# A reordered drain, an input row centred without its scale, and two convolution chunks moved across the round's end

**Trace summary.** The page is one execution under the profiler, slowest core; times in us unless marked ns, Lnnn a source line. Parts: engine busy times, 40 slices in busy tenths (PEclk is TensorE's granted clock), DMA queues, the critical chain, the costliest instruction groups (busy, mean ns, idle before and its releaser), DMA issues. The chain is left out here.

```text
span 395.7 us, 8099 instructions
## 1 busy us (share of the span) xinstructions
PE 294.3 (74%) x2228; PEld 248.4 (63%) x2228; DVE 357.1 (90%) x1838; ACT 272.6 (69%) x630; POOL 228.3 (58%) x376
## 2 busy tenths in 40 slices
PE   1656555978878796978788787969797887868694
PEld 0335343866757594857677575848586675758583
DVE  6998989899999999999999999999999999945673
ACT  4798777868586777777685968686776868463244
POOL 7586565446667655757476676665575676525000
PEclk9967585798999899999989999998989899977999
DMA  7574202002020302011020302030210300000001
GB/s 212 113 229 131 65 0 65 2 8 59 0 66 1 80 0 79 1 43 37 7 71 2 78 3 79 1 79 0 47 34 2 90 2 2 15 0 2 13 15 40
DMA packets 26760, 17.56 MB, mean 44 GB/s; under 512 B 3621, under 2 KB 26713, under 8 KB 26716
## 3 DMA queue, kind: packets, MB, share of 16 engines
q1 hardware_dynamic: 26716, 17.05, 16.0%
HBM read 14.95 MB, written 2.10 MB: 43 GB/s over the span
## 5 line engine op out<-in xcount | busy, mean ns | idle before, releaser
L1219 DVE MATCH_REPLACE8 wk<-top,wk 128x154 f32<-128x154 f32 x384 | 112.7, 304 | 0.0
L1213 DVE MAX8 top<-wk 128x8 f32<-128x154 f32 x384 | 94.5, 303 | 0.0
L683 PE MATMUL ps_a<-hid,diag 128*128 128x128 f32 x648 | 87.2, 283 | 0.0
L683 PEld LDWEIGHTS ps_a<-hid,diag 128*128 128x128 f32 x648 | 81.0, 192 | 1.2 <-issue 0.2
L619 PE MATMUL ps_s<-kbd,qT 128*128 128x308 f32 x124 | 50.6, 542 | 18.1 <-ACT ex L933 15.9
L933 ACT ACTIVATE ex<-ps_s,negmax 128x154 f32<-128x154 f32 x124 | 46.6, 400 | 0.4 <-DVE negmax L1203 0.3
L467 POOL TENSOR_TENSOR z<-th,yrow 128x1024 f32<-128x1024 f32 x13 | 30.7, 2359 | 23.7 <-ACT th L1014 23.7
L619 PEld LDWEIGHTS ps_s<-kbd,qT 128*128 128x128 f32 x124 | 25.7, 229 | 29.5 <-ACT ex L933 20.1
L1219 DVE MATCH_REPLACE8 wk<-top,wt 128x154 f32<-128x154 f32 x128 | 37.1, 303 | 0.0
L451 POOL TENSOR_TENSOR hid<-hraw,dqrow 128x1024 f32<-128x1024 f32 x15 | 35.5, 2364 | 0.7 <-ACT dqrow L1055 0.7
L443 POOL TENSOR_TENSOR ex<-ex,keep 128x512 f32<-128x512 f32 x30 | 34.9, 1164 | 0.0
(11 more groups left out here) (168 smaller groups left out, 704.5 us busy)
## 6 DMA issues: line engine op xcount, KB each, us to landing
wt<-in_fside_Bx8xSxS_dram SPq DMA_DIRECT2D x15, 616.0 KB, 4.6
out_dram<-res SPq DMA_DIRECT2D x16, 128.0 KB, 4.4
xs<-in_x_dram SPq DMA_DIRECT2D x1, 1536.0 KB, 9.4
hid<-in_L_ffn_w_dram SPq DMA_DIRECT2D x1, 1024.0 KB, 8.0
hid<-in_L_ffn_w_dram SPq DMA_DIRECT2D x2, 512.0 KB, 5.2
wt<-in_fside_Bx8xSxS_dram SPq DMA_DIRECT2D x2, 308.0 KB, 3.4
xs<-in_x_dram SPq DMA_DIRECT2D x2, 128.0 KB, 3.2
ctx_main<-in_ctx_dram SPq DMA_DIRECT2D x2, 128.0 KB
```

Of the source, the lines that this page charges most:

```text
L683: mm = pe.matmul(y_ps(s)[:, c], diag[:, c, k], hid[:, c, ds(col + k, P)], start=False, stop=(k == 2))
L1213: found[h] = step(dve.max(top8[:, h], src[:, u, h]))
L1219: ins = dve.match_replace(wk[:, u, h], top8[:, h], src[:, u, h], KNOCKED)
```

**Starting point.**

| | value |
|---|---|
| time, median of 3 | 398.21 us |
| profiled execution, its own time | 397.55 us |
| profiled execution, span | 395.7 us |
| DVE busy | 357.1 us (90%) |
| PE busy | 294.3 us (74%) |
| ScalarE (ACT) busy | 272.6 us (69%) |
| GpSimd (POOL) busy | 228.3 us (58%) |
| mean granted PE clock | 0.909 |

**Reference program.**

```python
# x: (2, 1024, 256); ctx: (2, 154, 256); fside: (2, 8, 1024, 154); 16 tiles of 128 rows
x = x + tanh(g_xattn) * xattn(layernorm(x), ctx, ctx, fside)   # softmax, times top-32-of-fside mask,
                                                               # renormalised, times v, layer norm, gamma/beta
x = x + tanh(g_ffn) * ffn(layernorm(x))

def act_quant(x):
    scale = 127.0 / clip(max(abs(x), -1), 1e-05)
    return clip(round(x * scale), -128, 127) / scale

def ffn(x):                       # w1, w2 ternary: round(w / mean|w|) in -1..1
    h = act_quant(x) @ wq1.T      # 256 -> 1024
    h = depthwise_conv1d(h, conv_w, conv_b)   # 3 taps along the sequence
    h = silu(h)
    return act_quant(h) @ wq2.T   # 1024 -> 256
```

**Change tried.** Four things are changed.

1. **Centred x1.** `xn` was `(x1 - mean) * rstd`, and is now `mean - x1`; `rstd` goes into the floor of the scale and into the factor put back on the diagonal, both on POOL.
2. **Output scale.** The products `dq1` and `dq2` leave DVE in the steady rounds; `dq2` is a POOL instruction now.
3. **Steady round on PE.** Chunks 6 and 7 of a tile's convolution move: chunk 6 behind the round's last instruction (the first product and the scale row), chunk 7 into the next round, between the two groups of turned attention weights.
4. **Drain.** The masking of tile 15's weights (`keep_top`) moves into DVE's last round; `silu` and `rescale_hid` of tiles 12 and 14 go to DVE from POOL; the quantisation of tile 12 moves behind that of tile 15's input; tile 13's convolution is all on PE, with its last column's third tap added apart (`edge_column`); for tiles 14 and 15 ACT does the centre tap of four chunks and DVE the side taps, in SBUF; the last tiles' PSUM places change and their last stages are done in halves.

The diff, cut:

```diff
 # POOL
+            def floor_of_x(t):
+                pool.wait_ge(rstd_done[2], t + 1)
+                pool.tensor_scalar(floor1[:], vareps[:, 2:3], rstd[:, 2:3], CLIP, ALU.mult,
+                                   ALU.mult).then_inc(floor_done, 1)
+                pool.wait_ge(wscale_done, 2)
+                pool.tensor_scalar(back1[:], rstd[:, 2:3], wmean[:, 0:1], -1.0, ALU.mult,
+                                   ALU.mult).then_inc(back_done, 1)
+            def scale_of_output(s, u):
+                pool.wait_ge(dq_ready, s + 1)
...
+                pool.tensor_tensor(dq2[:, u:u + 1], ramax2[:], wmean[:, 1:2], ALU.mult).then_inc(dq2_done, 1)
             def drain():
-                twice_silu(NT - 4)
+                add_output(NT - 5, (NT - 5) % 2)
                 make_rstd(NT - 1, 1)
-                rescale_hid(NT - 2)
                 make_rstd(NT - 1, 2)
-                add_output(NT - LAG_OUT - 1, (NT - LAG_OUT - 1) % 2)
+                floor_of_x(NT - 1)
                 scale_diagonal(NT - 1)
+                add_output(NT - 4, 0)
+                add_output(NT - 3, 1)
 # PE
             def attention(t, v, i=None):
                 exT_turn(t, v, 0)
...
+                if i is not None and live(i - LAG_OUT):
+                    convolve(i - LAG_OUT, range(HC - 1, HC))
                 if i is not None and live(i):
                     scores(i, 1)
                 exT_turn(t, v, 1)
...
                 if live(y):
-                    convolve(y, range(HALF, HC))
+                    convolve(y, range(HALF, HC if i == NT - 1 else HC - 2))
...
-                if live(t) and not (peeled and t == NT - 2):
+                if live(t) and not last:
                     first_product(t)
                     scale_row(t)
+                if live(y) and not last:
+                    convolve(y, range(HC - 2, HC - 1))
             def drain():
-                attention(t, v)
+                scale_row(NT - 2)
+                last_exT_turn(v, 0)
                 first_product(NT - 2)
-                scale_row(NT - 2)
+                last_exT_turn(v, 1)
+                pe.wait_ge(o_used, t)
+                pe.wait_ge(h2_scaled, t - LAG_OUT + 1)
+                attend(t, 0)
+                attend(t, 1)
                 turn_z(NT - 4)
-                convolve(NT - 3, range(HALF, HC - 2))
-                turn_zi(NT - 4)
-                convolve(NT - 3, range(HC - 2, HC))
+                convolve(NT - 3, range(3, HC))
+                convolve(NT - 2, range(HALF, HALF + 1), False)
                 turn_xi(t, NT - 4, 0)
                 scale_row(t)
                 first_product(t)
+                convolve(NT - 2, range(HALF + 1, HALF + 2), False)
+                convolve(NT - 1, range(HALF, HC))
+                convolve(NT - 2, range(HALF + 2, HC))
+                turn_zi(NT - 4)
+                turn_z(NT - 3)
                 second_product(NT - 4, NT)
-                convolve(NT - 2, range(HALF, HC - 2))
-                turn_z(NT - 3)
-                convolve(NT - 2, range(HC - 2, HC))
-                convolve(NT - 1, range(HALF))
...
 # ACT
-            def normalise(t):
-                act.wait_ge(shift_done[2], t + 1)
+            def centre_x(t):
+                act.wait_ge(rstd_in[2], t + 1)
...
-                act.activation(xn[:], xs[:, ds(t, 1)].rearrange("p a d -> p (a d)"), ACT.Identity, scale=rstd[:, 2:3],
-                               bias=mshift[:, 2:3]).then_inc(xn_done, 1)
+                act.activation(xn[:], xs[:, ds(t, 1)].rearrange("p a d -> p (a d)"), ACT.Identity, scale=-1.0,
+                               bias=mv[:, 2, 0:1]).then_inc(xn_done, 1)
 # DVE
-                a = step(dve.tensor_scalar(ramax1[:], amax1[:], CLIP, 1.0 / 127.0, ALU.max, ALU.mult))
...
-                dve.tensor_scalar(dq1[:], amax1[:], CLIP, wmean[:, 0:1], ALU.max, ALU.mult).then_inc(dq_done, 1)
+                dve.tensor_scalar(ramax1[:], amax1[:], floor1[:, 0:1], -1.0 / 127.0, ALU.max,
+                                  ALU.mult).then_inc(dq_done, 1)
...
-                b = step(dve.tensor_scalar(dq2[:, u:u + 1], amax2[:], 2.0 * CLIP, wmean[:, 1:2], ALU.max, ALU.mult))
             def drain():
-                keep_top(t, v, 0)
-                keep_top(t, v, 1)
+                silu(NT - 4)
+                rescale_hid(NT - 2)
                 attention_out(t, v)
-                dq = quantise_mid(NT - 4, 0)
                 attention_add(t)
                 a = result_stats(t)
                 spread(2, a)
                 quantise_in(t)
-                taps(NT - 3)
-                rescale_hid(t)
+                quantise_mid(NT - 4)
+                edge_column(NT - 3, slice(0, 3))
+                side_taps(NT - 2, 0)
+                rescale_hid(t, slice(HALF, HC))
+                rescale_hid(t, slice(0, HALF))
                 silu(NT - 3)
-                dq3 = quantise_mid(NT - 3, 1)
-                taps(NT - 2)
-                output(NT - 4, 0, dq)
-                silu(NT - 2)
-                last_silu(0)
-                dq = quantise_mid(NT - 2, 0)
-                last_silu(1)
-                output(NT - 3, 1, dq3)
-                dve.wait_ge(dve_step, dq)
-                dq_last = quantise_mid(NT - 1, 1)
-                output(NT - 2, 0, dq)
-                output(NT - 1, 1, dq_last)
+                side_taps(NT - 2, 2)
+                side_taps(t, 0)
+                side_taps(t, 2)
+                edge_column(NT - 2, slice(HALF, HALF + 2))
+                silu_halves(NT - 2)
+                quantise_mid(NT - 3)
+                silu_halves(t)
+                quantise_mid(NT - 2)
+                quantise_mid(t)
+                last_quantise_z()
+                last_copy_ziT()
+                output(NT - 2, 0)
+                output(t, 1)
```

More of the change, by code:

```diff
@@ L188, in zT_ps, with zi_ps, y_count, mid @@
         def zT_ps(s):
[L191 to L194, removed]
+            pair = pair_of(s) if isinstance(s, int) and s >= NT - 3 else ps_b
             return pair[:, :, :].rearrange("p b n -> p (b n)")
-        o_ps = ps_o[:, 0:H * VW].rearrange("p (h v) -> p h v", v=VW)
-        h2_ps = ps_o[:, 0:D]
+        def zi_ps(s):
+            if s == NT - 4:
+                return ps_o[:, :].bitcast(F16)
+            return m16
+        def y_count(s):
+            return {NT - 2: NT, NT - 1: NT - 1}.get(s, s + 1)
+        def mid(s):
+            return s % 4 if isinstance(s, int) and s >= NT - 4 else s % 2
+        o_ps = ps_o[:, 0:H * VW].rearrange("p (h v) -> p h v", v=VW)
+        last_zi_ps = [ps_s[:, n].bitcast(F16) for n in range(2)]
+        def h2_ps(s):
+            return ps_m[:, 0:D] if s == NT - 1 else ps_o[:, 0:D]
+        def dqrow_ps(t):
+            return ps_o[:, 0:P] if t == NT - 1 else ps_m[:, 0:P]
         m16 = ps_m[:, :].bitcast(F16)
@@ L247, in gated_block @@
         rstd_done = [sem(f"rstd_done{k}") for k in range(3)]
-        shift_done = [sem(f"shift_done{k}") for k in range(3)]
+        shift_done = [sem(f"shift_done{k}") for k in range(2)]
         gam_done = sem("gam_done")
@@ L625, in exT_turn @@
                 pe.wait_ge(keep_done, 2 * t + g + 1)
[L628 to L633, removed]
+                if g:
                     pe.wait_ge(exT_copied, 2 * t + 1)
@@ L637, in exT_turn, with last_exT_turn, remainder @@
                 for j in range(HG):
-                    pe.transpose(exT_ps(t, g)[:, j], ex[:, v, HG * g + j, 0:P], ident[:])
-                pe.transpose(exT_ps(t, g)[:, HG], ex_rem[:, v, HG * g:HG * g + HG].rearrange("p h k -> p (h k)"),
+                    pe.transpose(exT_ps(g)[:, j], ex[:, v, HG * g + j, 0:P], ident[:])
+                pe.transpose(exT_ps(g)[:, HG], ex_rem[:, v, HG * g:HG * g + HG].rearrange("p h k -> p (h k)"),
                              ident[:]).then_inc(exT_done, 1)
+            def last_exT_turn(v, g):
+                t = NT - 1
+                def remainder():
+                    pe.wait_ge(rem_done, 2 * t + g + 1)
+                    if g == 0:
+                        pe.wait_ge(dqr_copied, t)
+                    else:
+                        pe.wait_ge(exT_copied, 2 * t + 2)
+                    pe.transpose(last_rem_ps(g), ex_rem[:, v, HG * g:HG * g + HG].rearrange("p h k -> p (h k)"),
+                                 ident[:]).then_inc(exT_done, 1)
+                if g:
+                    remainder()
+                pe.wait_ge(keep_done, 2 * t + g + 1)
+                if g == 0:
+                    pe.wait_ge(yrow_done, NT - 3)
+                for j in range(HG):
+                    tr = pe.transpose(ps_a[:, g, j * P:j * P + P], ex[:, v, HG * g + j, 0:P], ident[:])
+                tr.then_inc(exT_done, 1)
+                if g == 0:
+                    remainder()
             def attend(t, g):
-                pe.wait_ge(exT_copied, 2 * t + g + 1)
+                pe.wait_ge(exT_copied, 2 * t + (2 * g + 2 if t == NT - 1 else g + 1))
```

(217 more changed lines are left out.)

203 lines of the change are left out of this document (119 added, 84 removed).

**Predicted.** The prediction took VectorE to bound the steady rounds and one chain the drain: 398.2 less 6 for the rounds and 8 for the drain is 384.2. It predicted 384.0 us, range 378.0 to 391.5.

**Outcome.** Change in run time: -2.9%.

The changed kernel takes 385.49 us (median of 4 runs, 383.69 to 386.89) against 396.78 us for the kernel before in runs beside it (395.27 to 399.06): a ratio of 0.971, 95% interval 0.964 to 0.978, or 11.3 us less. Every ratio here leaves out slow runs, those over 1.5% above the fastest of their kernel: one of the kernel before and two of one experiment. The profiled execution has a span of 385.1 us, 10.6 less than before.

What follows compares the result with a forecast made beforehand.

Steps and rivals of the forecast that it cites:

- Steady rounds, 6 us forecast: Steady rounds: VectorE's removed wait, 4.3 us, and half of two small products, 2.7 us, over some 14 rounds, taken as 6.
- the removed wait: Steady rounds: VectorE no longer waits for the normalised row, 3.7 us in 12 rounds, 4.3 us over some 14.
- half of the two products: Steady rounds: two small products leave VectorE, 2.4 and 2.3 us busy, half counted as neighbours overlap; 2.7 us.
- I count nothing: Steady rounds: each moved chunk, some 0.8 us, fits a TensorE gap of 1.05 or 0.78 us; no gain counted.
- Drain, 8 us kept of 10: Drain: terms sum to 10 us saved, 8 kept because the engines' new orders will wait for each other somewhere.
- One term: Drain, before tile 15's residual: moving tile 12's quantisation from between reciprocal and residual saves an estimated 3.5 us.
- The masking made early: Drain: masking tile 15's weights earlier saves an estimated 1.5 us.
- The 2 us for the hidden row: Drain: a row that waits for no root and a tanh no longer ahead of the scale copy save 2 us.
- the 3 us behind it: Drain, behind the hidden row: four of tile 15's eight chunks leave TensorE, VectorE does 16 side taps, not 24; 3 us.
- The opposite case: Steady rounds +11 us and drain +4 give 399.5 us or more, no gain; chances: within 1% 0.07, slower 0.04.
- Late scores and attention: Steady rounds: chunk 7 fills its gap, making scores, attention and turned z up to 0.8 us late in 14 rounds, +11 us.
- A clock that stays low: Drain: TensorE's clock stays low where the drain's chunks now stand before tile 15's first product, +4 us.

**Why the prediction was right in its time, and where its steps missed.**

Stated outright: the kernel became 11.3 us faster (10.6 in the profiled executions) mainly because DVE, which bounds the steady rounds, stopped waiting for the centred row and lost two small products: a round at full clock fell from 21.28 to 20.80 us, 5.3 us over the eleven rounds 4 to 14. In the same rounds the stretches of PE's lower clock cost 4.0 us less in this pair of profiles (2.2 less in another profile with the same steady rounds), rounds 1 to 3 took 1.2 us more, and the drain 2.1 us less. The forecast total lay close in part by luck: the rounds gave 2.1 us more than forecast and the drain 5.9 less, and the two misses partly cancelled.

**Steady rounds, 6 us forecast: 8.1 measured.** The sum of the removed wait (3.7 us in 12 rounds) and half of the two products was right in size for rounds at full clock, 6/14 = 0.43 us a round against 0.48 measured; it had no term for the lower clock. Its mechanism was not complete. The prediction held that the centred row needs only the mean, so that the wait goes. The row had two things ahead of it, POOL's shift from the inverse root and, in ACT's queue, the copy of the turned zi, and in the kernel before they end within 0.2 us of each other, at 237.05 and 237.18 us:

```profile
236.16 1.02 ACT L984 ACTIVATE ziT<-ps_m 128x1024 bf16<-128x1024 f16 x1 [1.08 <-PE ps_m L700]
236.78 0.27 POOL L422 TENSOR_SCALAR mshift<-mv,rstd 128x1 f32<-128x1 f32 x1
237.09 0.60 ACT L1028 ACTIVATE xn<-xs,mshift,rstd 128x256 f32<-128x256 f32 x1
```

With the centring and the products alone the round fell by 0.17 us only (21.11), and the kernel took 391.7 us; with the chunks alone it fell by nothing (21.27); with both by 0.48.

**"I count nothing" for the moved chunks: this step failed.** That each chunk fits into an idle place of PE (1.05 and 0.78 us a round) was right: PE's wait for the turned weights fell from 10.5 to 2.4 us in ten rounds, and DVE's attention wait did not grow. But with two chunks of 0.78 us gone from ahead of it, PE turns the quantised z as soon as ACT has it, ACT's copy ends earlier (ACT idles 0.71 us for it, where the kernel with the centring and products alone has 1.20), and the row behind it is let go: 0.3 us a round. With the row issued ahead of the copy, the chunks left where they were, and the centring and products as changed, the rounds took 20.95 us, DVE no longer waited for the row, and the kernel took 0.969 (0.962 to 0.975) of the time before, which, with the old drain, is as much as the whole change gave: the place of the row in ACT's queue is the shown cause of the wait that was left. The other 0.15 us a round is a wait for the scores that the moved chunks don't leave. The moved chunks also made the lower clock cheaper: with the chunks alone, a round with such a stretch was 0.56 us over a full-clock one instead of 1.17, and the kernel took 0.989 (0.985 to 0.993) of the time before. That PE's filled idle time is why is argued, not isolated by a run.

**Drain, 8 us kept of 10: 2.1 measured.** One term came as forecast: with tile 12's quantisation moved, the residual follows the reciprocal by 2.4 us instead of 5.5. The others did not. The masking made early brought almost nothing in the profiled execution: from its end to the reciprocal that opens tile 15's residual it was 5.8 us, before 6.0. The new order puts tile 14's first product between the two groups of turned weights, where it took 1.91 us at a granted clock of 0.50; in the old order it ran behind the attention. With the clock at 1.00, in another execution of the same instructions, the 5.8 us were 4.2. The 2 us for the hidden row and the 3 us behind it turned into losses of 0.6 and 0.7. The scale of the input row did come 0.7 us sooner after the residual (2.9 us, before 3.6), but then the new order made a wait: tile 15's first product writes the part of PSUM, PE's output memory, that holds tile 12's turned z, so it waits for ACT's quantised z, which ACT issued behind a tanh. PE idled 2.94 us there, its clock fell, and the next 5.9 us ran at 0.54. And the 3 us rested on a miscount: 16 side taps were to replace 24 taps behind the hidden row, but twelve of the 24 stood ahead of it (at 366.5 to 369.9 us, the row at 371.3), and behind it DVE does twelve in both kernels. With the two instructions exchanged the kernel took 380.3 us, 5.2 us less, its ratio to the kernel before being 0.956 (0.949 to 0.963). Its profiled drain is 37.05 us, 7.3 less than before, near the 8 that were forecast. Against the changed kernel's drain 1.3 us is the shorter wait, 2.4 us stands behind it, where the granted clock was higher, and 1.5 us ahead of it, where nothing had been changed. How much of the last two every execution has isn't settled; the kernel's four runs with the exchange had mean clocks of 0.922 to 0.935, those of the changed kernel 0.910 to 0.927.

**The opposite case.** Late scores and attention (up to 0.8 us in each round) did not appear at full clock, where DVE waits for neither; in the three rounds of lower clock it waited 0.8 to 1.3 us for the scores. A clock that stays low in the chunks ahead of tile 15's first product was also feared: those ran at 1.00 (348.6 to 355.0 us), and it was the idle stretch behind them that was followed by 0.54, worth some 2.4 us. The sum given for this case, 384.2 + 11 + 4, is 399.2 us and not 399.5.

**What to carry to other kernels.**

When an instruction on a side engine starts late, look for what stands ahead of it in its own queue as well as for what its inputs wait for: here both ended within 0.2 us, and removing either alone gave a third of the gain or none. Where an engine has idle places just ahead of a wait, work moved into them isn't neutral, since everything behind its old place comes earlier. In a hand-ordered drain, list for each product whose PSUM it reuses and which queue the last reader stands in; one exchange of two instructions was worth more there than the whole reordering.

**What the runs showed of the hardware.**

An idle stretch of PE was paid twice in the drain. After 3.1 us with 0.21 us of work the granted clock was 0.54 over the next 5.9 us, and sixteen matmuls of 128 columns took 1.86 us, where at full clock they took 1.05. The granted clock also differs between executions of the same instructions: the stretch from the last masking to tile 15's reciprocal took 5.8 us at 0.71 in one and 4.2 us at 1.00 in another. In steady rounds with PE busy for four fifths of the time the clock still fell for a part of some rounds (mean 0.92), before in six of eleven and after in three, at the price of 0.7 to 1.3 us each.
